# The first attention of a four-layer transformer on pairs of batches, with shared zero-filled key and value matrices, and a rotation whose sums are split between two engines

## The diff under test

- The load fills two matrices with zeros on GpSimd and then writes keys and values of two batches (m and m + 8) into opposite corners: k0 has 128 rows and 2x56 columns for a pair, v0 128 rows and 2x64 columns. The keys are fp32 and no longer split into two parts on VectorE.
- The queries of layer 0 have a function of their own. They are stored as fp32, with batch m in rows 0 to 63 and batch m + 8 in rows 64 to 127; ScalarE writes the even heads, VectorE the odd ones, and there is no low part.
- A step of the first attention takes one pair: 7 matmuls give the scores of both batches, which stay in PSUM for all of the softmax; the weights are divided by their sum before 7 transposes of 128x128; then two matmuls of 448 columns give the contexts already turned, and four ScalarE copies place them. The transposes back and GpSimd's placing are gone.
- GpSimd adds one half of each rotated pair, VectorE the other. Turned blocks use two PSUM banks in turn in place of one.
- The mask, the tables and the first two context pairs are loaded during the first normalisation, and the steps are written out in place of a loop.
- In layers 1 to 3 the opening row maxima are taken by one reduction over 1500 columns for each of seven tiles.

```diff
...
+        loaded, zeroed, tanh_done = st.sem("loaded"), st.sem("zeroed"), st.sem("tanh_done")
+        k0, v0 = G["k0"], G["v0"]
...
+                sp.wait_ge(zeroed, 2)
+                for u in range(2):
+                    sp.dma_start(k0[64 * u:64 * u + 64, :, S * u:S * u + S],
+                                 G["ctx0T"][:, HALF * u:HALF * u + HALF].rearrange("d (m s) -> d m s", s=S)
+                                 ).then_inc(loaded, 16)
+                    sp.dma_start(v0[64 * u:64 * u + S, :, D * u:D * u + D],
+                                 G["ctx0N"][:, B // 2 * u:B // 2 * u + B // 2, :]).then_inc(loaded, 16)
+            @block.gpsimd
+            def _(pool):
+                pool.memset(k0[:, :, :], 0.0).then_inc(zeroed, 1)
+                pool.memset(v0[:, :, :], 0.0).then_inc(zeroed, 1)
...
-            def _(dve):
-                dve.wait_ge(loaded, 112)
-                dve.tensor_copy(G["k0"][:, 0, :], k0[:, :]).then_inc(k0_done, 1)
-                dve.wait_ge(k0_done, 1)
-                dve.tensor_tensor(G["k0"][:, 1, :], k0[:, :], G["k0"][:, 0, :].bitcast(FP32),
-                                  ALU.subtract).then_inc(k0_done, 1)
...
+    BANKS = (6, 7)
+    ROWS = ((0, 120), (120, KP))
...
+    def sines(self, pool, m):
+        if m >= 2:
+            pool.wait_ge(self.in_n[m % 2], m // 2 * 32)
+        if m:
             pool.wait_ge(self.sum_n, 2 * m)
...
-    def sums(self, dve, m, u, first):
-        dve.wait_ge(self.cos_n, m + 1)
-        if not first:
-            dve.wait_ge(self.turned, 3 * m)
-            dve.wait_ge(self.out_n, 32 * m)
...
+    def sums(self, eng, m, e):
+        eng.wait_ge(self.cos_n, m + 1)
+        if m:
+            eng.wait_ge(self.turned, 3 * m)
+            eng.wait_ge(self.out_n, 32 * m)
+        cn, cm = (v.rearrange("p b (c e d) -> p c b e d", e=2, d=D // 2) for v in (self.cn[:, m % 2], self.cm[:]))
         cr = self.cr[:].rearrange("p c b (e d) -> p c b e d", e=2)
-        for e in range(2):
-            dve.tensor_tensor(cr[:, :, :, e], cn[:, :, :, e], cm[:, :, :, 1 - e], ALU.add).then_inc(self.sum_n, 1)
-    def turn(self, pe, m, g, first):
+        eng.tensor_tensor(cr[:, :, :, e], cn[:, :, :, e], cm[:, :, :, 1 - e], ALU.add).then_inc(self.sum_n, 1)
...
+    def bank(self, m, g):
+        return self.G["PS"][self.BANKS[(3 * m + g) % 2]]
+    def turn(self, pe, m, g):
         pe.wait_ge(self.sum_n, 2 * m + 2)
-        if not first:
-            pe.wait_ge(self.lo_t, 3 * m + g)
+        if 3 * m + g >= 2:
+            pe.wait_ge(self.lo_t, 3 * m + g - 1)
...
+                    for dst, src in G["ahead"]:
+                        sp.dma_start(dst, src).then_inc(G["ahead_in"], 16)
...
+def short_queries(nc, G, A, q):
+    PS, xT = G["PS"], G["xT"]
+    with Stage(nc, "q0") as st:
+        q_ready, even_done, odd_done = (st.sem(n) for n in ("q_ready", "even_done", "odd_done"))
+        groups = [(p, e) for p in range(NP) for e in range(2)]
+        def place(n, odd):
+            p, e = groups[n]
+            return (q[64 * e:64 * e + 64, :, 2 * p + odd, :],
+                    PS[n % 4][64 * odd:64 * odd + 64, 0:HALF].rearrange("p (b s) -> p b s", s=S))
...
+                for n, (p, e) in enumerate(groups):
+                    if n >= 4:
+                        pe.wait_ge(even_done, n - 3)
+                        pe.wait_ge(odd_done, n - 3)
+                    for k in range(KC):
+                        last = pe.matmul(PS[n % 4][:, 0:HALF],
+                                         A[:, k, 2 * p:2 * p + 2, :].rearrange("p h d -> p (h d)"),
+                                         xT[:, k, HALF * e:HALF * e + HALF], start=k == 0, stop=k == KC - 1)
+                    last.then_inc(q_ready, 1)
...
+            def _(act):
+                for n in range(len(groups)):
+                    act.wait_ge(q_ready, n + 1)
+                    dst, src = place(n, 0)
+                    act.activation(dst, src, ACT.Copy).then_inc(even_done, 1)
             @block.vector
             def _(dve):
+                for n in range(len(groups)):
+                    dve.wait_ge(q_ready, n + 1)
+                    dst, src = place(n, 1)
+                    dve.tensor_copy(dst, src).then_inc(odd_done, 1)
...
+def attend_short(nc, G, rot, q, ctxT):
...
+    GROUPS = ((0, 4), (4, NT))
+    with Stage(nc, "att0") as st:
+        p, pT = st.sb("p", [128, NT, 2, 64]), st.sb("pT", [128, T])
...
+        def scored(m, g):
+            a, z = GROUPS[g]
+            return PS[2 * (m % 2) + g][:, 0:(z - a) * 2 * S].rearrange("p (t u k) -> p t u k", u=2, k=S)
...
+                def scores(m):
+                    if m >= 2:
+                        pe.wait_ge(scaled, 2 * m - 2)
+                    for g, (a, z) in enumerate(GROUPS):
+                        for t in range(a, z):
+                            o = (t - a) * 2 * S
+                            last = pe.matmul(PS[2 * (m % 2) + g][:, o:o + 2 * S],
+                                             q[:, m].rearrange("p h s -> p (h s)")[:, 128 * t:128 * t + 128],
+                                             k0[:, m, :], start=True, stop=True)
+                        last.then_inc(s_ready, 1)
+                def turn(m):
+                    for g, (a, z) in enumerate(GROUPS):
+                        pe.wait_ge(scaled, 2 * m + g + 1)
+                        if g == 0 and m:
+                            pe.wait_ge(placed, 4 * m)
+                        for t in range(a, z):
+                            last = pe.transpose(PS[4 + g][:, 128 * (t - a):128 * (t - a) + 128],
+                                                p[:, t].rearrange("p u k -> p (u k)"), ident[:, :])
+                        last.then_inc(t_ready, 1)
+                def weigh(m):
+                    pe.wait_ge(t_copied, 2 * m + 2)
+                    for g in range(2):
+                        pe.matmul(PS[4 + g][:, 0:HALF], v0[:, m, :], pT[:, HALF * g:HALF * g + HALF],
+                                  start=True, stop=True).then_inc(o_ready, 1)
+                pe.wait_ge(padded, 1)
+                scores(0)
+                for m in range(B // 2):
+                    if m:
+                        rot.turn(pe, m - 1, 0)
+                        rot.turn(pe, m - 1, 1)
+                    if m < LAST:
+                        scores(m + 1)
+                    if m:
+                        rot.turn(pe, m - 1, 2)
+                    if m == LAST:
+                        rot.turn(pe, m, 0)
+                        rot.turn(pe, m, 1)
+                    turn(m)
+                    weigh(m)
+                rot.turn(pe, LAST, 2)
+            @block.vector
+            def _(dve):
+                dve.wait_ge(G["ahead_in"], G["ahead_expected"])
+                for m in range(B // 2):
+                    for g, (a, z) in enumerate(GROUPS):
+                        dve.wait_ge(s_ready, 2 * m + g + 1)
+                        dve.tensor_tensor(scored(m, g), scored(m, g),
+                                          mask[:, a:z, :].unsqueeze(2).broadcast_to([128, z - a, 2, S]),
+                                          ALU.add).then_inc(masked, 1)
+                    for g, (a, z) in enumerate(GROUPS):
+                        dve.wait_ge(masked, 2 * m + g + 1)
+                        dve.tensor_reduce(mx[:, a:z, :], scored(m, g), AX.X, ALU.max).then_inc(maxed, 1)
+                    for g in range(2):
+                        dve.wait_ge(maxed, 2 * m + g + 1)
+                        dve.tensor_tensor(scored(m, g), scored(m, g), of_rows(mx, g), ALU.subtract).then_inc(centred, 1)
+                    if m:
+                        rot.turned_lows(dve, m - 1, 0)
+                        rot.turned_lows(dve, m - 1, 1)
+                    rot.cosines(dve, m)
+                    if m == LAST:
+                        rot.turned_lows(dve, m - 1, 2)
+                        rot.sums(dve, m, 0)
+                    for g, (a, z) in enumerate(GROUPS):
+                        dve.wait_ge(exp_done, 2 * m + g + 1)
+                        dve.tensor_reduce(rs[:, a:z, :], scored(m, g), AX.X, ALU.add).then_inc(summed, 1)
+                    for g, (a, z) in enumerate(GROUPS):
+                        dve.wait_ge(summed, 2 * m + g + 1)
+                        dve.reciprocal(rs[:, a:z, :], rs[:, a:z, :]).then_inc(inverted, 1)
+                    if m:
+                        dve.wait_ge(t_ready, 2 * m)
+                    for g, (a, z) in enumerate(GROUPS):
+                        dve.wait_ge(inverted, 2 * m + g + 1)
+                        dve.tensor_tensor(p[:, a:z, :, 0:S], scored(m, g), of_rows(rs, g),
+                                          ALU.mult).then_inc(scaled, 1)
+                    if m < LAST:
+                        if m:
+                            rot.turned_lows(dve, m - 1, 2)
+                        rot.sums(dve, m, 0)
                 for g in range(3):
+                    rot.turned_lows(dve, LAST, g)
...
```

(112 more changed lines are left out.)

257 lines of the change are left out of this document (52 added, 205 removed).

## What the kernel has to compute

```python
# layer 0, folded: A[h] = Wq[h]^T Wk[h] and Bm[h] = Wv[h]^T Wo[h]
q      = layernorm(x) @ A                     # 16 batches, 16 heads, 56 rows, width 64
s      = q @ ctx[:, :56].T                    # 56 x 56 per batch and head
p      = softmax(scale * (s + causal_mask))
x      = x + tanh(g) * sum_h (p @ ctx[:, :56]) @ Bm[h]
# needed by layers 1 to 3: the rotated context, 1500 keys of width 64 per batch
kv_rope = kv_c * cos + rotate_half(kv_c) * sin
# layers 1 to 3: scores against all 1500 keys, softmax with the true row maximum
attn   = softmax(q_r @ k_r.T)
```

## Baseline

| | before |
|---|---|
| time, median of 3 | 2622.87 us |
| the profiled execution, its own time | 2621.18 us |
| its span | 2619.4 us |
| TensorE busy | 2382.8 us (91%) |
| VectorE busy | 1616.8 us (62%) |
| ScalarE busy | 979.4 us (37%) |
| GpSimd busy | 814.2 us (31%) |
| first scores of the first attention | 71.90 us |
| TensorE's granted clock, 84 to 282 us | 0.50 |
| first attention, mean of one, VectorE: mask, maximum, subtraction, sum (128x392) | 555, 561, 1352, 530 ns |
| the same, VectorE: reciprocal, scaling (128x448) | 201, 622 ns |
| the same, ScalarE: exponential (128x392), copy of turned weights (56x512, 56x384) | 528, 591, 479 ns |
| the same, ScalarE and VectorE: high part, low part of a turned block (128x500) | 588, 676 ns |
| the same, VectorE: product with the cosines (125x1536) | 2020 ns |

### One profiled run, no edit

The page is one execution under the profiler, slowest core; times in us unless marked ns, Lnnn a source line. Parts: engine busy times, 40 slices in busy tenths (PEclk is TensorE's granted clock), DMA queues, the critical chain, the costliest instruction groups (busy, mean ns, idle before and its releaser), DMA issues. The chain is left out here.

```text
span 2619.4 us, 33757 instructions
## 1 busy us (share of the span) xinstructions
PE 2382.8 (91%) x11268; PEld 1695.7 (65%) x11268; DVE 1616.8 (62%) x2686; ACT 979.4 (37%) x1461; POOL 814.2 (31%) x485
## 2 busy tenths in 40 slices
PE   7787779988999999599899999989899999995998
PEld 4676669974665665476466665589555665655997
DVE  3545544427777776668777777531477777754444
ACT  3223134423444444121244444411424444532443
POOL 0223023300444444036244454410124444421332
PEclk9555789977999999789799999979879999997999
DMA  2334164306434340312343433049453434302332
GB/s 40 95 109 130 59 178 157 104 19 192 97 86 107 90 104 21 114 40 85 90 104 84 113 91 92 21 149 370 151 133 80 116 88 95 89 8 60 117 117 86
DMA packets 110749, 267.27 MB, mean 102 GB/s; under 512 B 26035, under 2 KB 62813, under 8 KB 106690
## 3 DMA queue, kind: packets, MB, share of 16 engines
q1 hardware_dynamic: 109954, 263.87, 36.7%
q0 software_dynamic: 672, 1.84, 0.2%
HBM read 219.08 MB, written 46.41 MB: 101 GB/s over the span
## 5 line engine op out<-in xcount | busy, mean ns | idle before, releaser
L1207 DVE TENSOR_REDUCE keep_top<-banks 128x1 f32<-128x500 f32 x1008 | 656.6, 676 | 269.4 <-PE banks L1146 264.5
L1265 ACT ACTIVATE att_ex<-banks 125x896 f32<-125x896 f32 x576 | 526.4, 918 | 260.4 <-PE banks L1135 238.7
L1315 POOL TENSOR_TENSOR att_acc<-att_acc,att_two 125x896 f32<-125x896 f32 x186 | 393.4, 2115 | 447.9 <-DVE att_two L1222 434.0
L1163 PE MATMUL banks<-att_ex,att_v 125*64 125x448 f32 x2304 | 464.7, 545 | 0.0
L1146 PE MATMUL banks<-keep_kh,keep_qt 128*128 128x500 f32 x1008 | 393.2, 439 | 17.4 <-DVE keep_top L1207 6.9
L1222 DVE TENSOR_TENSOR att_two<-att_ex 125x896 f32<-125x896 f32 x288 | 316.1, 1136 | 48.2 <-ACT att_ex L1265 47.8
L1135 PE MATMUL banks<-keep_qt,keep_kh 128*125 128x448 f32 x1152 | 333.5, 371 | 2.3 <-ACT att_ex L1265 2.3
L1135 PE MATMUL banks<-att_qm,att_kl 65*125 65x448 f32 x1152 | 331.8, 369 | 0.0
L1163 PEld LDWEIGHTS banks<-att_ex,att_v 125*64 125x64 f32 x2304 | 152.5, 136 | 247.9 <-issue 200.9
L1593 PE MATMUL banks<-moe_xs,moe_w 128*128 128x448 f32 x1272 | 280.1, 370 | 24.0 <-DVE moe_xs L1708 23.2
L1146 PEld LDWEIGHTS banks<-keep_kh,keep_qt 128*128 128x128 f32 x1008 | 188.1, 197 | 174.9 <-issue 85.7
(11 more groups left out here) (240 smaller groups left out, 2585.2 us busy)
## 6 DMA issues: line engine op xcount, KB each, us to landing
keep_kh<-kvt_hi SPq DMA_DIRECT2D x96, 375.0 KB, 5.1
q_rows<-mats_q SPq DMA_DIRECT2D x24, 896.0 KB, 4.2
keep_qt<-q_rows SPq DMA_DIRECT2D x48, 448.0 KB, 6.4
moe_raw<-L_experts_dram SPq DMA_DIRECT2D x53, 384.0 KB, 4.2
att_kl<-kvt_lo SPq DMA_DIRECT2D x48, 375.0 KB, 8.2
att_v<-kvn SPq DMA_DIRECT2D x24, 720.0 KB
sort_wu<-L_experts_dram SPq DMA_DIRECT2D x14, 1024.0 KB, 9.4
moe_cb<-comb_rows SPq DMA_DIRECT2D x62, 224.0 KB
```

The costliest lines, as they stand in the source:

```text
L1163: last = pe.matmul(PS[WEIGHED][64 * e:64 * e + 64, 0:HALF], v[:, s // 2, u, s % 2, :], ex[:, u % RING, e, :], start=u == 0, stop=u == UNIT ...
L1207: dve.tensor_reduce(top[:, s % 2, n // NS, n % NS:n % NS + 1], PS[6 + (PIECES * s + n) % 2][:, 0:SB], AX.X, ALU.max).then_inc(mx_done, 1)
L1265: act.activation(ex[:, u % RING], scored, ACT.Exp).then_inc(exp_done, 1)
L1315: pool.tensor_tensor(a, two[:, 0] if n == 1 else a, two[:, n % 3], ALU.add).then_inc(gathered, 1)
```

## A guess before measuring

TensorE's listed order bound the old attention step; afterwards a 14.2 us chain would. Savings of 96 us in the stage, 8 in the openings and 2 in the queries sum to 106 us, giving 2518 us, between 2496 and 2543.

## Measured

Change in run time: -4.6%.

The changed kernel took 2502.55 us (median of 4 runs, 2501.11 to 2503.35) against 2622.96 us: a ratio of 0.9541, 95% interval 0.9524 to 0.9557, 120.4 us less. Its profiled execution has a span of 2499.3 us, 120.1 us less than the one before.

A forecast was written before the change was run, and what follows sets the result against it.

The forecast's parts named there:

- TensorE's listed order binds the step before: First attention, old kernel: TensorE's groups in line sum to about 21 us of a 25.7 us step, the rest waiting.
- a chain through transposes, values, context groups, high and low part, cosines, sums and scaling sets the step: First attention, changed kernel: this dependency chain, 13.0 us before handovers, is longer than TensorE's or VectorE's work.
- a way to a slower kernel: First attention: DMA and engine collisions hold a step to 27 us, kernel near 2630 us; chance of slower 0.01.
- 13.0 us of chain and 1.2 us of handovers, 14.2 us a step: First attention, changed kernel: busy times along the chain total 13.0 us, about 14.2 us with ten handovers.
- TensorE's work of 11.6 us a step and VectorE's of about 11: First attention, changed kernel: each engine's work in a step, both shorter than the chain; score instructions 3.5 us.
- 14 us for filling and draining: First attention, changed kernel: some 14 us beyond seven step periods, for a stage of about 115 to 120 us.
- the 96 us of its sum: First attention: saving from the stage taking about 115 to 120 us instead of 216 us.
- The openings of layers 1 to 3 save 8 us: Layer openings: seven reductions of about 1.6 us replace 21 of 0.68 us, nearly 3 us a layer.
- The queries save 2 us, the load nothing: Before the first attention: queries lose a 2 us serial tail; the load's zeroing about offsets its lost VectorE work.
- The case in which VectorE binds at 11.5 us under a full clock: First attention: if the clock stays full, VectorE bounds a step at 11.5 us, kernel near 2495 us; no separate chance.

## Afterwards

### What the prediction had right, and which term was mis-sized

**The main cause.** The kernel became 120 us faster because the first attention needs far less of TensorE's time in line: 296 instructions and 64.8 us of busy time in the changed stage, against 720 and 161.1 us before. The stage fell from 212.4 to 101.0 us, 111.4 of the 120 us. A step before took 25.7 us, of which TensorE was busy 20.2 us and waited 5.5 us for ScalarE's results. That work in this line bound the old stage is shown for the scores: with the low part of the keys left out of the kernel before, TensorE's scores fell by 3.0 us a step, and the step fell from 25.9 to 22.9 us, with the clock at 0.50 in both. That the other groups count in the same way is read from the timeline, where they stand in the same line, and was not tested. A step after the change is 11.5 us.

**How much of it is the clock.** TensorE's granted clock was 0.51 in the mean of the old stage and 0.76 in the new one. That it matters is shown by adding useless products of 3.2 us a step to the kernel before, in the gap ahead of its weight transposes: the clock was 0.59 to 0.68 in windows of 25 us, the step fell to 23.3 us in the mean, and the kernel took 2601.1 us, 22 us less. The rest is less work. As an estimate: 161.1 us at 0.51 and 64.8 us at 0.76 are 82 and 49 us of work at full clock, so at 0.50 the new work would take about 98 us; of the 96 us of TensorE time that were saved, some 63 are fewer and larger instructions and some 33 the clock. Of the time of the new stage the clock is worth much less, as the scores no longer stand in line and the values ran at 0.50 in nearly all steps. What it gives back there, by the steps of the trace: from the transposes to the values 2.3 us at the low clock and 1.9 us in the mean, from the turned blocks to the cosines 3.3 us at most and 2.9 us in the mean. By this estimate the new stage would be some 7 us longer with the clock at 0.50 throughout. No run held it there, so both estimates are argued, not shown.

**Point by point.**

- *TensorE's listed order binds the step before.* Right; leaving out the low part of the keys shows it for the scores (3.0 us less of them, 3.0 us less a step). The forecast had about 21 us of TensorE work in a step, 20.2 were measured. It let the old stage last 216 us; it lasted 212.4.
- *After, a chain through transposes, values, context groups, high and low part, cosines, sums and scaling sets the step.* Right in one direction: with one PSUM bank for the turned context blocks instead of two, which lengthens that chain, the step grew from 11.5 to 13.46 us and the kernel took 0.9606 of the time before, where the change alone takes 0.9541. But the chain is not alone. With half of the values left out, 1.5 us or more a step, the step fell by only 0.45 us, and in three of six steps the cosines waited 1.1 to 1.3 us for GpSimd's sines, which waited for the DMA load of the next pair. With the scores cut into single batches, one step happened to have its values at full clock and took 9.35 us, and the next 13.57 us, with the sines waiting 5.7 us for the load: 22.9 us for the two, twice 11.5 us. The prediction named the DMA rate, 216 GB/s, as a way to a slower kernel; 241 GB/s were moved in the steady steps, and the path through the load, the sines and the cosines is nearly as long as the chain.
- *13.0 us of chain and 1.2 us of handovers, 14.2 us a step.* This is the mis-sized term: 11.5 us were measured, and over seven steps that is 19 us of the stage. The parts in one step: transposes and copy to the first value product 1.7 us (2.3 forecast), values to the turned blocks 3.1 (3.1), turned blocks, high and low part 3.1 (3.5), cosines 1.7 (2.0), row sums and reciprocals 1.25 (1.5), scaling 0.7 (0.6). That sums to 11.6 us with all handovers in it. The forecast counted busy times end to end, where the copy and the second group of transposes run beside each other, added handovers on top, and took the clock as 0.50 throughout, where part of the transposes and context blocks run at full speed. The values kept the low clock and came out as forecast.
- *TensorE's work of 11.6 us a step and VectorE's of about 11.* In the step from 102.02 to 113.61 us they were busy 8.5 and 9.5 us. The 14 score instructions took 1.7 to 2.3 us and not 3.5 us. Neither engine's sum bound the step.
- *14 us for filling and draining.* 20.5 us were measured (101.0 less seven times 11.5), which gave back 6.5 us. The forecast's own terms, 14 us and seven steps of 14.2 us, add up to 113.4 us; it gave the stage 115 to 120 us, and the 96 us of its sum go with the 120. So 6.6 us of it have no term.
- *The openings of layers 1 to 3 save 8 us.* They save 3.3, 3.3 and 2.9 us, 9.5 us: seven reductions of 1.7 us in place of 21 of 0.68 us, whose starts lay 0.78 us apart.
- *The queries save 2 us, the load nothing.* The queries save 1.2 us and start 0.7 us later, so the first scores start 0.6 us earlier in all.
- *Not foreseen:* the output product and the routing take 1.1 us more.
- The misses partly cancel: the stage lost 111.4 us where 96 were forecast, the openings 1.5 us more than forecast, the start and the output product 2.5 us less, and the time of 2502.6 us lies 15 us under the 2518 us that were given. The case in which VectorE binds at 11.5 us under a full clock and the kernel takes near 2495 us was the closer one, though the 11.5 us came about in another way: VectorE had 1.4 to 3.1 us of idle time in such a step, TensorE's clock was not full, and giving VectorE GpSimd's half of the rotation's sums as well changed the ratio by 0.0008 (0.9549, interval 0.9533 to 0.9565).

**Where the parts of the change stand.** GpSimd's half of the rotation's sums: no measurable share (0.2 us a step in the trace of the kernel without it). The pairing of the scores as such: none in the new order, since cutting them back into single batches (3.2 us instead of 1.7 us in a step) fitted TensorE's gap, with a ratio of 0.9537. The second bank for turned blocks: 17 us, of which the clock of the weight transposes, which fell with one bank, is a part (0.4 us of 1.95 us a step). The openings: 9.5 us. What stays is the new form and order of the attention's work in a step: the scores are out of line (they took 6.2 us in line before), the values are one group of four instructions in 3.35 us where a group of 28 took 6.23 us, both at a clock of 0.50, seven of fourteen weight transposes are gone, and so are all eight transposes back, with the waits for ScalarE's copies between them; TensorE's wait ahead of the weight transposes is about as long as before (2.4 to 3.1 us, 3.2 us before). These were not undone one by one.

### What to carry to other kernels

Before changing a stage, take away one group of instructions of the engine that seems to bind, and see whether the step falls by exactly that group's time; if so, what is moved out of that engine's line is gain, until another path is as long. When summing a new chain, place the pieces on a timeline rather than adding busy times, and allow for the clock: the same four value instructions took 1.77 us at full clock and 3.35 us at half. Then look for the path that stands next: here it ended 0.0 to 1.5 us before the chain that was shortened, and took back what was cut from it. It is seen in steps that happen to run faster, and in what the steps behind them wait for.

### What the runs showed of the hardware

- The granted clock stood at 0.50 from 84 to 282 us in the old stage, although TensorE was busy 119 of 150 us between 100 and 250 us, and ran without a recorded gap from 182.65 to 199.97 us in one step. With products of 448 columns added in the gap of each step it stood at full speed for the values that followed in some steps, and had fallen again by the scores. What the chip wants for the full clock was not settled. The Trainium skill, page "TensorE: Matmul & The Clock Gate", Part 1 (The HAM clock gate), tells of two states, idle at 1.2 GHz and busy at 2.4 GHz, set by how busy the engine has been. The two levels agree with this trace, and so does the rise after added work; where the engine was busy four fifths of the time and the clock still stood low, the measurement decides.
- Two matmuls with 64 stationary columns each, written to partitions 0 to 63 and 64 to 127, ran side by side: eight in 3.25 us against four with 128 columns in 3.35 us, both at 0.50. The Trainium skill, page "TensorEngine Tiling (Array Packing)", section "Tiling Modes", says that different tiles of the array can load and multiply in parallel; this trace agrees. A zero-filled pair matrix thus wins nothing over two half-width products in the number of cycles.
- VectorE's subtraction of the maximum took 1352 ns in the mean before, both operands in SBUF, with a range of 566 to 2333 ns. The seven of sixteen that took 2.1 us or more all started while GpSimd's product with the sines ran (one at 177.03 us, beside the product from 175.43 us for 3.43 us). That the product is the cause was not tested. After, on PSUM, it took 620 and 502 ns for 448 and 336 elements. The mean of the cosines fell from 2020 to 1748 ns.
